# A four-layer graph network on one core: layer 2 reassociated, one operation for the last layer's coefficients, new bank plan and orders

## The chip, the cores and the metric

The kernel runs on one core of one Trainium2 chip. The metric is the device time of one launch in microseconds (us). One launch computes eight independent graphs, one after another.

A core has a matrix engine (TensorE, PE in the rows; its weight loads are PEld) that writes into PSUM, eight banks of 128 x 512 f32, and three engines for elementwise work: VectorE (DVE), ScalarE (ACT) and GpSimd (POOL). SyncE (SP) issues most DMAs. Each engine works through its own instructions in order, and they wait for each other by semaphores.

## The reference

Eight graphs (B) of 1024 nodes (N) and 256 features (D). Every layer adds to x what it computes from h, the rectified layernorm of x:

```
h = relu(layernorm(x));  x = x + L0(h, adj);  h = relu(layernorm(x));  x = x + L1(h, adj) ; ... L2, L3

L0: weight = adj * exp((h Wq.T + bq) (h Wk.T + bk).T);  weight /= row sum;  out = weight (h Wv.T + bv)
L1: out = (adj h) w
L2: agg = adj h / max(row sum of adj, 1e-6);  out = relu([h, agg] W.T)
L3: Xw = h Wv + bv;  sj = Xw aw[:D];  si = Xw aw[D:]
    a = adj * exp(leaky_relu(sj[None, :] + si[:, None] + ab, 0.2));  transition = a / (row sum of a + 1e-12)
    out = relu(h Wk0 + transition h Wk1 + transition transition h Wk2 + biases)
```

The rectifiers of L2 and L3 stand inside `out`. The text counts layers 1 to 4, the code L0 to L3.

## The kernel before

The 1024 nodes are eight blocks of 128 rows (`NB`), the 256 features two halves (`FB`), and a row of adj two chunks of 512 columns (`CH`). f32 operands are split for TensorE into a high and a low part in fp32r (`..._hi`, `..._lo`), and each product is three matmuls (`three`, L863 to L865): high by high, high by low, low by high. The split costs a copy on ScalarE (the high part) and a subtraction on VectorE (the low part).

Each layer begins, block by block, with `stats` (VectorE), `rstds` (POOL, three operations), `norm` (ScalarE: h), `tr` (TensorE, two transposes of h), `ht` (the split of the transposed h, ScalarE and VectorE) and `pj` (TensorE: h times the layer's weights), followed by `right` (the split of the projection).

- Layer 1: a score tile of 128 x 512 (`score`, two banks), exp on ScalarE (`expo`), times adj on VectorE (`product`, M in the steps below), copy on ScalarE (`p_split`), subtraction on VectorE (`p_split`, L below), and `weigh`, which adds the tile's part to the four accumulators of this chunk. Sixteen tiles t; two consecutive ones share one of the two adj buffers. Beside them adj itself is split into `a_hi` and `a_lo` for the layers after (`adj_hi` on ScalarE, `split_adj` on VectorE, A below). SP refills an adj buffer when both its products and its split are done (`freed`, L286). The order in the loop on VectorE is product(t+1), p_split(t), and after each odd t split_adj (L804 to L811).
- Layer 2: adj (h w), that is, first `pj` with w, then `agg` over eight blocks. The sum has two more columns, one of them ones, whose result is the row sum of adj.
- Layer 3: `agg` with the projected h, times the reciprocal of that sum (`divide2`, `res2`).
- Layer 4: `right3`, `si_row` and `si_copy` bring sj and si into place; `leaky` (two operations of 128 x 512 on VectorE per pair of tiles), `exp3` (ScalarE), `product3` (VectorE, one of 128 x 1024), `w_split` (ScalarE copy, VectorE subtraction), `weighed` (TensorE, V in the orders). `gh` computes h times [Wk1, Wk0] (G), `g1_copy` copies it, `divide` (D0) and `res3a` (Y) finish the first sum, and `agg` runs a second time (L3B) with its result. In that time layernorm and score matrices (`t_product`) of the next graph are made.

From layer 2 on the order of every engine's work is written out as strings, such as `BLOCKS_PE`, `WEIGHTS_DVE`; a letter is a step and the digit its block or tile. PSUM banks are given by small functions (`tr_bank`, `pj_bank`, `j % ACCS`).

Of the kernel before, what the change touches and what calls it, by code (L numbers as in the profile page):

```python
# [60 lines left out]
BLOCKS_DVE = ("X0 S0 X1 S1 X2 S2 H0 X3 S3 H1 X4 S4 R0 H2 R1 X5 S5 H3 X6 S6 R2 H4 R3 X7 S7 H5 R4 H6 R5 "
              "H7 R6 R7 Q0")
# [4 lines left out]
WEIGHTS_PE = ("O4 T0 O5 T1 J0 O6 T2 J1 I0 T3 J2 T4 I1 O7 J3 I2 T5 I3 G0 J4 G1 T6 J5 I4 T7 J6 G2 I5 J7 "  # L67
              "G3 I6 G4 I7 G5 V0 G6 V1 V2 V3 G7 V4 V5 V6 V7")
WEIGHTS_ACT = ("N0 H0 N1 N2 H1 R0 N3 H2 R1 N4 H3 R2 N5 H4 R3 N6 C0 N7 H5 G0 R4 H6 E0 H7 G1 R5 R6 E1 W0 "
               "G2 R7 E2 C1 W1 G3 E3 G4 W2 E4 G5 W3 E5 W4 E6 G6 W5 E7 W6 G7 W7 K0 K1 K2 K3")  # L70
# [20 lines left out]
def gnn_program(nc, x_d, adjT_d, Wq_d, Wk_d, bq_d, bk_d, WvT_d, bv_d, w1_d, w2_d,
                wv3T_d, bv3_d, aw_d, ab_d, wk2_d, wk10_d, bk3_d, out_d):
    ctx = ExitStack()
    with ctx:
# [139 lines left out]

        def pj_bank(l, j):
            if l == 0:
                return (6, 7)[j % 2]
            return 6 if j % 2 == 0 or (l == 1 and j < BPC) else 4

        def last_use(bank, l, j):  # L240

            q = l * NB + j
            return next((p + 1 for p in range(q - 1, -1, -1) if bank(*divmod(p, NB)) == bank(l, j)), 0)
# [879 lines left out]
```

## Time and profile before

| | |
|---|---|
| median of 3 runs | 1595.21 us (1593.71 to 1595.26) |
| the profiled execution | 1591.38 us, span 1589.6 us |
| granted TensorE clock, mean | 0.999 |
| PE busy | 1551.3 us (98%), 11164 matmuls |
| DVE busy | 1047.4 us (66%), 2470 instructions |
| ACT busy | 789.0 us (50%), 1649 instructions |
| POOL busy | 402.1 us (25%), 888 instructions |
| DMA | 88.92 MB, mean 56 GB/s |

Busy is the union of an engine's records over the span. A matmul's record is longer than the step from its start to the next start, since matmuls overlap. The graphs follow each other at 195 us; the rows below are of the fifth one, whose first score starts at 813.98 us, but for one group from the end of the fourth and one from the start-up.

### The profile page before, as it was taken

To read this page: it belongs to the slowest core of one execution; us is meant where nothing else is said; L and a number is where in the kernel's file an instruction comes from. 1 tells how busy PE (TensorE), PEld (TensorE's weight loads), DVE (VectorE), ACT (ScalarE), POOL (GpSimd) and SP (SyncE) were. 2 spreads that over 40 slices of the span, in tenths; PEclk is the share of its full clock that TensorE was granted. 3 is DMA by queue.
4 is the path that set the end of the run, shared out by engine and by line. 5 is a ranking of instruction groups with operands and counts; after the bars stand their busy time and mean duration, and the time that the engine had idled before them with its cause. 6 is when DMAs were issued, how large, how long until landed. Compare 5 with 4: busy or idle time off the path is not lost.

```text
span 1589.6 us, 29234 instructions
## 1 busy us (share of the span) xinstructions
PE 1551.3 (98%) x11164; PEld 1444.5 (91%) x11164; DVE 1047.4 (66%) x2470; ACT 789.0 (50%) x1649; POOL 402.1 (25%) x888
## 2 busy tenths in 40 slices
PE   6999999999999999999999999999999999999999
PEld 5899998999989999899998999989999899998998
DVE  5655957559575586746867478674775738766484
ACT  4543736347363473534635355453654537455371
POOL 6122141222312222132322224122250222502211
PEclk9999999999999999999999999999999999999999
DMA  4210302103121031210211102120121201212021
GB/s 133 80 54 1 107 27 80 54 1 107 41 67 54 1 107 40 67 54 15 93 54 55 53 28 81 54 86 22 42 75 58 94 1 56 65 54 67 1 70 38
DMA packets 54986, 88.92 MB, mean 56 GB/s; under 512 B 3392, under 2 KB 21440, under 8 KB 54848
## 3 DMA queue, kind: packets, MB, share of 16 engines
q1 hardware_dynamic: 53472, 85.87, 16.7%
q8 instruction: 90, 1.47, 0.4%
q10 hardware_dynamic: 1376, 1.18, 0.3%
q14 instruction: 48, 0.39, 0.1%
HBM read 78.65 MB, written 8.39 MB: 55 GB/s over the span
## 4 chain that ended last, share of the span: by engine, by line
PE 65%; DVE 19%; DMA 5%; issue 5%; ACT 4%; POOL 2%; ACTq 0%; DVEq 0%; SPq 0%
PE ps L863 21%; PE ps L864 20%; PE ps L865 20%; DMA adj_in<-adjT_dram 5%; PE ps L875 3%; DVE a_work L732 3%; DVE a_lo L725 3%; DVE a_lo L747 2%; DVE a_work L741 2%; DVE p_lo L717 2%; DVE p_work L713 1%; ACT a_work L521 1%; POOL nmr L355 1%; POOL rstd L353 1%; DVE bn L608 1%
## 5 line engine op out<-in xcount | busy, mean ns | idle before, releaser
L863 PE MATMUL ps<-r_hi,a_hi 128*128 128x256 f32 (+1 forms) x2048 | 587.3, 287 | 5.5 <-DVE x L649 2.4
L865 PE MATMUL ps<-r_hi,a_lo 128*128 128x256 f32 (+1 forms) x2048 | 576.3, 281 | 0.0
L864 PE MATMUL ps<-r_lo,a_hi 128*128 128x256 f32 x2048 | 576.2, 281 | 0.0
L863 PEld LDWEIGHTS ps<-r_hi,a_hi 128*128 128x128 f32 x2048 | 385.6, 188 | 15.9 <-issue 11.7
L864 PEld LDWEIGHTS ps<-r_lo,a_hi 128*128 128x128 f32 x2048 | 387.5, 189 | 3.4
L865 PEld LDWEIGHTS ps<-r_hi,a_lo 128*128 128x128 f32 x2048 | 386.6, 189 | 0.0
L351 POOL TENSOR_SCALAR ve<-mv 128x1 f32<-128x1 f32 x248 | 47.7, 192 | 1076.3 <-DVE mv L610 1069.6
L453 ACT ACTIVATE h<-x,nmr,rstd 128x256 f32<-128x256 f32 x192 | 116.2, 606 | 205.5 <-POOL nmr L355 203.7
L614 DVE TENSOR_TENSOR ht_lo<-ps,ht_hi 128x256 fp32r<-128x256 f32 x256 | 106.9, 418 | 156.7 <-ACT ht_hi L458 156.3
L458 ACT CAST ht_hi<-ps 128x256 fp32r<-128x256 f32 x256 | 94.9, 373 | 140.0 <-PE ps L875 139.9
L863 PE MATMUL ps<-r_hi,p_hi 128*128 128x258 f32 x512 | 148.9, 291 | 13.1 <-DVE p_lo L717 12.7
L713 DVE TENSOR_TENSOR p_work<-p_work,adj_in 128x512 f32<-128x512 f32 x128 | 88.4, 691 | 102.3 <-DMA adj_in<-adjT_dram 50.1
L623 DVE TENSOR_TENSOR r_lo<-ps,r_hi 128x256 fp32r<-128x256 f32 x192 | 80.3, 418 | 105.7 <-ACT r_hi L474 105.7
L353 POOL TENSOR_TENSOR rstd<-ve,minus_half 128x1 f32<-128x1 f32 x248 | 140.8, 568 | 20.7
L505 ACT ACTIVATE p_work<-ps,g 128x512 f32<-128x512 f32 x128 | 88.0, 687 | 116.3 <-PE ps L865 115.1
L865 PE MATMUL ps<-r_hi,p_lo 128*128 128x258 f32 x512 | 144.3, 282 | 0.0
L864 PE MATMUL ps<-r_lo,p_hi 128*128 128x256 f32 x512 | 144.1, 282 | 0.0
L474 ACT CAST r_hi<-ps 128x256 fp32r<-128x256 f32 x256 | 99.3, 388 | 73.8 <-PE ps L865 73.8
L863 PEld LDWEIGHTS ps<-r_hi,p_hi 128*128 128x128 f32 x512 | 96.3, 188 | 31.5 <-DVE p_lo L717 26.9
L863 PE MATMUL ps<-ht_hi,t_hi 128*128 128x512 f32 x256 | 101.3, 396 | 0.8 <-DVE t_lo L758 0.8
L864 PE MATMUL ps<-ht_lo,t_hi 128*128 128x512 f32 x256 | 100.4, 392 | 0.0
L865 PE MATMUL ps<-ht_hi,t_lo 128*128 128x512 f32 x256 | 100.1, 391 | 0.0
(122 smaller groups left out, 3251.9 us busy)
## 6 DMA issues: line engine op xcount, KB each, us to landing
adj_in<-adjT_dram SPq DMA_DIRECT2D x128, 512.0 KB, 3.7
out_dram<-x SPq DMA_DIRECT2D x15, 512.0 KB, 3.0
x_in<-x_dram SPq DMA_DIRECT2D x7, 1024.0 KB, 5.7
x_in<-x_dram SPq DMA_DIRECT2D x4, 256.0 KB, 5.3
w_raw<-w_dram SPq DMA_DIRECT2D x1, 512.0 KB, 7.2
wk_raw<-wk_dram SPq DMA_DIRECT2D x1, 512.0 KB, 8.0
bk_raw<-bk_dram SPq DMA_DIRECT2D x1, 384.0 KB, 8.4
wk_raw<-wk_dram ACTq DMA_DIRECT2D x1, 256.0 KB, 3.8
```

The costliest lines, as they stand in the source:

```text
L351: gp.tensor_scalar(ve[:, j:j + 1], mv[:, j, 1:2], LN_EPS, 1.0, ALU.add, ALU.mult).then_inc(ve_done, 1)
L353: gp.tensor_tensor(rstd[:, j:j + 1], ve[:, j:j + 1], minus_half[:], ALU.pow).then_inc(rstd_done, 1)
L453: sc.activation(h[:, (q - 1) % HRING], src[:, j], ACT.Relu, bias=nmr[:, j:j + 1], scale=rstd[:, j:j + 1]).then_inc(h_done, 1)
L458: sc.copy(ht_hi[:, :, blk(j)], ps[:, tr_bank(l, j), 0:D].rearrange("p (a n) -> p a n", a=FB)).then_inc(hthi_done, 1)
L474: sc.copy(r_hi[k][:, j, 0:D], ps[:, pj_bank(l, j), 0:D]).then_inc(rhi_done, 1)
L505: sc.activation(p_work[:, t % RING], ps[:, S_BANK + t % 2], ACT.Exp, bias=g[:, m:m + 1]).then_inc(exp_done, 1)
L614: ve_.tensor_tensor(ht_lo[:, :, blk(j)], ps[:, tr_bank(l, j), 0:D].rearrange("p (a n) -> p a n", a=FB), ht_hi[:, :, blk(j)].bitcast(F32), ...
L623: ve_.tensor_tensor(r_lo[k][:, j, 0:D], ps[:, pj_bank(l, j), 0:D], r_hi[k][:, j, 0:D].bitcast(F32), ALU.subtract).then_inc(rlo_done, 1)
L713: ve_.tensor_tensor(p_work[:, t % RING], p_work[:, t % RING], adj, ALU.mult).then_inc(mul_done, 1)
L863: mm(out, a_hi_, b_hi, start=first, stop=False)
L864: mm(out[:, 0:b_lo.shape[-1]], a_hi_, b_lo, start=False, stop=False)
L865: return mm(out, a_lo_, b_hi, start=False, stop=last)
```

## The change

**Layer 2** becomes (adj h) w. h is split as it is (`h_split`: ScalarE copy, VectorE subtraction, both from SBUF), is the stationary operand of `agg1`, and adj the moving one with 512 columns; the result is (adj h) transposed, in four banks (halves c of the nodes, f of the features). `at_split` splits it from PSUM into `ht_hi`, `ht_lo`, and `out1` multiplies by w, block by block. Layer 2 has no transposes and no `pj` any more, and no column of ones: the row sum of adj is made in layer 3, whose sum is two columns wider, and `res2` makes its reciprocal, for blocks 0 to 3 together and then for each.

**Layer 4**: exp is taken twice as one would without the rectifier, once of 0.8 si + sj on 128 x 512 and once of 0.2 sj on a column (`esj`), and one VectorE operation per tile takes the larger of the two and multiplies by adj. `leaky` is gone, `product3` is two operations of 512 columns in place of one of 1024; `mul3_done` counts tiles and no longer pairs.

**Banks**: `ACC_BANK` names the bank of each accumulator by layer; the second chunk of layer 1 takes 6, 7, 0, 1, so that layer 2 may begin in 2 and 3. New waits follow from it, among them: `weighed(4)` waits for all eight `g1_copy`, `exp3` waits for layer 3's sums before it writes over their operand.

**Orders**: all of them are new, and layer 1's, which were loops, are strings now. DMAs for wv, bv and wv3 move from ScalarE's queue to SP's; adj 0 and adj 1 come after wv and the attention weights there.

The diff, cut (layer 1's and layer 2's orders, and the last layer's, in full for the engines that matter):

```diff
+ENDS_DEG = {0: BPC, **{j: j + 1 for j in range(BPC, NB)}}
+ACC_BANK = {L0: (0, 1, 2, 3, 6, 7, 0, 1), L2: (0, 1, 2, 3, 4, 0, 1, 2), L3A: (0, 1, 2, 3, 4, 5, 6, 7),
+            L3B: (0, 1, 2, 3, 4, 6, 0, 1)}
+FIRST_LAYER_PE = ("J0 J1 S0 J2 S1 J3 S2 J4 S3 J5 W0 S4 J6 J7 W1 S5 W2 W3 S6 S7 W4 S8 S9 W5 W6 W7 S10 S11 S12 W8 W9 W10 "
+                  "S13 W11 S14 S15 a0 W12 W13 a1 W14 W15 a2")
+FIRST_LAYER_DVE = ("R0 R1 M0 R2 R3 M1 L0 A0 R4 R5 L1 M2 M3 A1 L2 L3 M4 L4 M5 R6 R7 A2 M6 M7 L5 L6 L7 A3 M8 A4 x0 s0 x1 "
+                   "L8 M9 M10 s1 L9 L10 x2 M11 A5 L11 M12 M13 B0 x3 s2 M14 L12 s3 L13 L14 B1 B2 A6 M15 L15 A7 B3")
+BLOCKS_PE = ("b0 a3 b1 b2 c4 d4 c5 d5 c6 d6 c7 d7 b3 e4 P0 P1 e5 P2 P3 f4 f5 T0 f6 e6 e7 f7 T1 J0 T2 P4 P5 P6 P7 "
+             "T3 J1 J2 F0 J3 T4 T5 F1 J4 F2 F3 J5 T6 T7 F4 J6 J7 F5 F6 F7")
+BLOCKS_DVE = ("x4 x5 s4 x6 s5 s6 x7 s7 B4 B5 B6 B7 A0 A1 X0 X1 S0 S1 X2 S2 X3 S3 H0 A2 A3 X4 X5 H1 H2 S4 S5 R0 H3 "
+              "X6 X7 R1 S6 S7 H4 R2 R3 R4 H5 H6 H7 R5 R6 R7")
+WEIGHTS_PE = ("O4 O5 T0 T1 O6 J0 T2 T3 J1 O7 T4 J2 I0 J3 G0 I1 I2 I3 T5 T6 G1 G2 J4 T7 J5 J6 I4 I5 J7 I6 G3 I7 G4 "
+              "G5 G6 V0 G7 V1 V2 V3 V4 V5 V6 V7")
+WEIGHTS_ACT = ("N0 N1 H0 H1 N2 N3 H2 R0 H3 N4 R1 N5 H4 R2 R3 N6 G0 H5 H6 C0 N7 E0 R4 H7 R5 R6 W0 R7 G1 G2 G3 C1 E1 "
+               "E2 W1 W2 E3 G4 E4 W3 G5 W4 E5 G6 G7 W5 E6 E7 W6 W7 K0 K1 K2 K3")
+WEIGHTS_DVE = ("X0 S0 X1 S1 X2 X3 S2 S3 X4 H0 H1 X5 S4 S5 H2 X6 H3 S6 R0 X7 H4 S7 H5 H6 R1 R2 P0 R3 H7 R4 R5 R6 R7 "
+               "W0 P1 P2 W1 W2 P3 P4 W3 W4 P5 D0 Y0 W5 P6 P7 Y1 W6 Y2 Y3 W7")
+FIRST_PE = "M0 M1 T0 b0 b1 T1 o0 T2 T3 T4 J0 T5 t0 T6 T7 t1 J1 t2 t3 c0 c1"
+FIRST_DVE = "S0 S1 S2 S3 S4 M0 S5 S6 S7 M1 C0 B0 H0 G0 H1 H2 H3 H4 H5 H6 H7 t0 t1 t2 t3 V0"
...
+            def h_split(i, l, j):
+                dve.wait_ge(rhi_done, i * LNS + NB + j + 1)
+                ve_.tensor_tensor(r_lo[1][:, j, 0:D], h[:, (NB + j) % HRING], r_hi[1][:, j, 0:D].bitcast(F32),
+                                  ALU.subtract).then_inc(rlo_done, 1)
+
+            def at_split(i, k):
+                c, f = divmod(k, 2)
+                dve.wait_ge(athi_done, i * 4 + k + 1)
+                ve_.tensor_tensor(ht_lo[:, f, chunk(c)], ps[:, AT_BANKS[k]], ht_hi[:, f, chunk(c)].bitcast(F32),
+                                  ALU.subtract).then_inc(atlo_done, 1)
...
             def exp3(i, v):
...
+                if v < NV // 2:
+                    act.wait_ge(sj_done, i * NB + mb.stop)
+                    sc.activation(esj[:, mb], sj[:, mb], ACT.Exp, scale=0.2).then_inc(esj_done, 1)
                 for m in range(mb.start, mb.stop):
-                    act.wait_ge(leaky_done, i * NT + 2 * v + m - mb.start + 1)
-                    sc.activation(a_work[:, m, n], a_work[:, m, n], ACT.Exp,
-                                  bias=sj2[:, m:m + 1]).then_inc(e3_done, 1)
+                    sc.activation(a_work[:, m, n], si8[:, n], ACT.Exp, bias=sj[:, m:m + 1]).then_inc(e3_done, 1)
...
             def product3(i, v):
...
-                ve_.tensor_tensor(a_work[:, mb, n], a_work[:, mb, n], adj_in[:, v % 2],
-                                  ALU.mult).then_inc(mul3_done, 1)
-
-            def leaky(i, v):
...
+                dve.wait_ge(esj_done, i * BPC + v % BPC + 1)
                 for m in range(mb.start, mb.stop):
-                    ve_.tensor_scalar(a_work[:, m, n], si8[:, n], sj8[:, m:m + 1], 0.0,
-                                      ALU.add, ALU.max).then_inc(leaky_done, 1)
+                    dve.wait_ge(e3_done, i * NT + 2 * v + m - mb.start + 1)
+                    ve_.scalar_tensor_tensor(out=a_work[:, m, n], in0=a_work[:, m, n], scalar=esj[:, m:m + 1],
+                                             in1=adj_in[:, v % 2, m - mb.start], op0=ALU.max,
+                                             op1=ALU.mult).then_inc(mul3_done, 1)
...
+            def agg1(i, c, f, m):
...
+                pe.wait_ge(alo_done, i * NV + NV // 2 * c + m // 2 + 1)
+                pe.wait_ge(rlo_done, i * LNS + NB + m + 1)
+                last = three(ps[:, AT_BANKS[2 * c + f]], r_hi[1][:, m, blk(f)], r_lo[1][:, m, blk(f)],
+                             a_hi[:, m, chunk(c)], a_lo[:, m, chunk(c)], m == 0, m == NB - 1)
...
+            def out1(i, j):
...
+                for fb in range(FB):
+                    last = three(ps[:, OUT1_BANKS[j % 2], 0:D], ht_hi[:, fb, blk(j)], ht_lo[:, fb, blk(j)],
+                                 w1[0][:, fb], w1[1][:, fb], fb == 0, fb == FB - 1)
...
+                elif v == NV // 2:
+                    pe.wait_ge(g1_done, i * NB + NB)
```

In these strings, on TensorE: J is pj, S score, W weigh, a and b are agg1 for the first and second half of the nodes (both halves of the features), c, d, e, f one half each, P is out1, T tr, F and O parts of agg, I si_row, G gh, V weighed, o the bias product of the start, t t_product. On VectorE: M, L, A as above, x and X residuals, s and S stats, B h_split, A in BLOCKS at_split, H ht, R right, P product3, W w_split, D divide, Y res3a; B in FIRST is the bias product's operands. On ScalarE N is norm, E exp3, W w_split, G g1_copy, C si_copy.

## Rows read from the trace of the kernel before

**Rows 1.** Windows of one graph: length, busy us (records) by engine, clock, DMA share

```profile
951.00:977.00 26.00, 25.60 (x202) 24.92 (x202) 24.97 (x46) 18.16 (x29) 3.61 (x9) 1.00 0.42 137
...
sum 195.00, PE 192.56 PEld 179.60 DVE 130.50 ACT 98.52 POOL 49.16; mean PE 32.09 PEld 29.93 DVE 21.75 ACT 16.42 POOL 8.19
```

**Rows 2.** Timeline of PE, a last layer's second sum: start, us, line, operands, shape

```profile
787.47 0.28 PE L864 MATMUL ps<-r_lo,a_hi 128*128 128x256 f32 x1
...
788.66 0.28 PE L865 MATMUL ps<-r_hi,a_lo 128*128 128x256 f32 x1
788.79 0.38 PE L875 MATMUL ps<-ident,h 128*128 128x128 f32 x2
...
789.12 0.28 PE L864 MATMUL ps<-r_lo,a_hi 128*128 128x256 f32 x1
```

**Rows 3.** Timeline of PE, the first two score tiles of a graph

```profile
814.20 0.39 PE L864 MATMUL ps<-ht_lo,t_hi 128*128 128x512 f32 x1
...
816.50 0.39 PE L865 MATMUL ps<-ht_hi,t_lo 128*128 128x512 f32 x1
```

**Rows 4.** Timeline of PE around late starts; brackets: idle before, its releaser

```profile
851.06 0.39 PE L865 MATMUL ps<-ht_hi,t_lo 128*128 128x512 f32 x1
852.18 0.39 PE L863 MATMUL ps<-r_hi,p_hi 128*128 128x258 f32 x1 [0.73 <-DVE p_lo L717]
...
870.17 0.36 PE L863 MATMUL ps<-r_hi,a_hi 128*128 128x258 f32 x1 [0.31 <-DVE x L649]
...
933.01 0.28 PE L865 MATMUL ps<-wk_hi,ht_lo 128*128 128x258 f32 x1
933.41 0.44 PE L875 MATMUL ps<-ident,h 128*128 128x128 f32 x2
...
950.63 0.40 PE L865 MATMUL ps<-wk_hi,ht_lo 128*128 128x512 f32 x1
951.14 0.36 PE L863 MATMUL ps<-r_hi,a_hi 128*128 128x258 f32 x1
...
968.70 0.36 PE L863 MATMUL ps<-r_hi,a_hi 128*128 128x258 f32 x1 [0.29 <-DVE a_lo L747]
```

**Rows 5.** Timeline of DVE, first layer in the middle

```profile
836.00 1.22 DVE L725 TENSOR_TENSOR a_lo<-adj_in,a_hi 128x1024 fp32r<-128x1024 f32 x1
...
840.92 0.69 DVE L713 TENSOR_TENSOR p_work<-p_work,adj_in 128x512 f32<-128x512 f32 x1 [2.12 <-DMA adj_in<-adjT_dram]
...
842.14 1.22 DVE L725 TENSOR_TENSOR a_lo<-adj_in,a_hi 128x1024 fp32r<-128x1024 f32 x1
```

**Rows 6.** Timeline of DVE in the last layer's weighs

```profile
954.68 1.22 DVE L732 TENSOR_TENSOR a_work<-a_work,adj_in 128x1024 f32<-128x1024 f32 x1
...
956.95 0.88 DVE L741 TENSOR_SCALAR a_work<-si,sj 128x512 f32<-128x512 f32 x2
957.75 1.22 DVE L732 TENSOR_TENSOR a_work<-a_work,adj_in 128x1024 f32<-128x1024 f32 x1
```

**Rows 7.** Timeline of ACT in the last layer's weighs

```profile
954.85 1.50 ACT L521 ACTIVATE a_work<-a_work,sj 128x512 f32<-128x512 f32 x2
956.09 0.74 ACT L531 COPY terms<-ps 128x512 f32<-128x512 f32 x1
...
957.53 1.49 ACT L521 ACTIVATE a_work<-a_work,sj 128x512 f32<-128x512 f32 x2
```

**Rows 8.** Timeline of POOL, one block's layernorm; then beside a VectorE split

```profile
873.59 0.19 POOL L351 TENSOR_SCALAR ve<-mv 128x1 f32<-128x1 f32 x1
...
874.52 0.26 POOL L355 TENSOR_SCALAR nmr<-mv,rstd 128x1 f32<-128x1 f32 x1
...
973.60 0.75 POOL L355 TENSOR_SCALAR nmr<-mv,rstd 128x1 f32<-128x1 f32 x1
...
973.56 1.40 DVE L692 TENSOR_TENSOR r_lo<-terms,r_hi 128x256 fp32r<-128x256 f32 x4
```

**Rows 9.** Timeline of PE in the start-up

```profile
23.94 0.90 PE L859 MATMUL ps<-bb,ones 128*128 128x2 f32 x4 [3.57 <-DVE bb L781]
```

More of the change, by code:

```diff
@@ L37 @@
 RW = D + 2
-ACCS = 4
 S_BANK = 4
@@ L61 @@
[L61 to L70, printed above, removed]
@@ L232, in tr_bank, with bank_of, steps_of @@
                 return (5, 4)[j % 2]
-            return 7 if j % 2 == 0 or (l == 1 and j < BPC) else 5
+            if l == 2 and j < BPC:
+                return (0, 1)[j % 2]
+            return ((5, 7) if l == NEXT else (7, 5))[j % 2]
         def pj_bank(l, j):
-            if l == 0:
+            if l == 0 or (l, j) == (2, 1):
                 return (6, 7)[j % 2]
[L238 to L243, printed above, removed]
+            return (6, 4)[j % 2]
+        NEXT = 4
+        AT_BANKS, OUT1_BANKS = (2, 3, 4, 5), (2, 3)
         T_BANKS = (7, 5, 7, 5)
         T_FIRST = (0, 1, 0, 1)
-        SI_BANKS = (0, 1)
-        GH_BANKS = (2, 3, 7, 6, 5, 4, 7, 6)
-        NEXT = 4
+        SI_BANKS = (3, 0)
+        SI_FREE = (L2 + 4, L2 + 6)
+        GH_BANKS = (1, 2, 7, 6, 5, 4, 7, 6)
+        GH_FREE = (L2 + 7, L2 + 8)
         def term(which, j):
             return terms[:, which + j // BPC, j % BPC]
-        def bank_of(k):
-            return slice(k.start % ACCS, k.start % ACCS + k.stop - k.start)
+        def bank_of(a, k):
+            return slice(ACC_BANK[a][k.start], ACC_BANK[a][k.start] + k.stop - k.start)
+        def steps_of(order):
+            return ((step[0], int(step[1:])) for step in order.split())
         def blk(j):
@@ L547, in _ @@
             for i in range(B):
-                if i > 0:
-                    right(i, 0, 0)
-                    right(i, 0, 1)
-                expo(i, 0)
-                adj_hi(i, 0)
-                for t in range(NT):
-                    if t + 1 < NT:
-                        expo(i, t + 1)
-                    if t == 0:
-                        right(i, 0, 2)
-                    p_split(i, t)
-                    if t % 2 == 1 and t + 1 < NT:
-                        adj_hi(i, (t + 1) // 2)
-                    if t < 5:
-                        right(i, 0, t + 3)
-                    for what, j in AFTER.get(t, ()):
-                        what(i, 1, j)
-                for l, order in ((1, TAIL_ACT), (2, BLOCKS_ACT), (3, WEIGHTS_ACT)):
-                    for what, j in order.split():
-                        steps[what](i, l, int(j))
+                for what, j in steps_of(FIRST_LAYER_ACT):
+                    if i > 0 or what != "R" or j > 1:
+                        first[what](i, j)
+                for what, j in BLOCKS_ACT.split():
+                    steps[what](i, 1 if what == "N" else 2, int(j))
+                for what, j in WEIGHTS_ACT.split():
+                    steps[what](i, 3, int(j))
                 for what, j in LAST_ACT.split():
@@ L908, in agg @@
+                width = D if a == L3B else RW
+                last = three(ps[:, ACC_BANK[a][j], 0:width], a_hi[:, m, blk(j)], a_lo[:, m, blk(j)],
                              r_hi[k][:, m, 0:width], r_lo[k][:, m, 0:D], m == 0, m == NB - 1)
@@ L979, in run @@
                         weighed(i, j)
+                    elif what in "ab":
+                        for half in range(2):
+                            agg1(i, "ab".index(what), half, j)
+                    elif what in "cdef":
+                        agg1(i, *divmod("cdef".index(what), 2), j)
+                    elif what == "P":
+                        out1(i, j)
                     else:
```

293 lines of the change are left out of this document (155 added, 138 removed).

## Prediction

> **What bounds the kernel now.** I read the windows of one graph first. From one graph's first score to the next it takes 195.0 us, and TensorE is busy for 192.56 of them [rows 1]; matmuls overlap, so the busy time says only that TensorE hardly rests. What a matmul really takes is the step between two starts. In the sums over adj ten steps of 256 columns take 788.66 - 787.47 = 1.19 us, 0.119 each [rows 2]; in the scores ten steps of 512 columns take 816.50 - 814.20 = 2.30 us, 0.230 each [rows 3]. Two transposes between such steps lengthen 788.66 to 789.12 to 0.46 us where two steps would be 0.24: a pair costs 0.22 us [rows 2]. So the time is TensorE's work plus its stalls, and I looked for steps that are too long. At 851.06 the next start comes 1.12 us later where 0.23 is due: 0.89 lost, waiting for p_lo from VectorE; four us later the same again, and the earlier weighs lose some 0.1 each: 2.0 in all. The first matmul of the second layer, at 870.17, idles 0.31 by its bracket, and a record of 0.28 outlasts its step of 0.12 by 0.16, so 0.47 is lost; in the same way 0.45 at 968.70, in the last layer's weighs. Between these, five waits lose 1.3 (the first: 933.41 - 933.01 = 0.40 where 0.12 is due, the last: 951.14 - 950.63 = 0.51 where 0.23 is due) [rows 4]. Together 4.2 us per graph.
>
> Two stages make these stalls. In the first layer VectorE's order puts split_adj (A) behind the next product (M) and p_split (L), and the two adj buffers are refilled only after A: from one A to the next is 842.14 - 836.00 = 6.14 us, of which M waits 2.12 for the transfer [rows 5]. TensorE needs less for such a pair of tiles, 12 x 0.230 + 24 x 0.119 = 5.6, so the loop over the transfer sets the pace. In the last layer VectorE is busy for 24.97 of 26 us [rows 1]: product and split together take 956.95 - 954.68 = 2.27 and the two leaky operations 957.75 - 956.95 = 0.80 [rows 6], 3.07 per pair against 24 x 0.119 = 2.86 on TensorE.
>
> **TensorE's work.** Layer 2 as (adj h) W1 takes h itself, normed but not transposed, as stationary operand. It removes 8 pairs of transposes, 8 x 0.22 = 1.76 us, and 192 matmuls of 256 or 258 columns, 192 x 0.119 = 22.85; it adds 96 of 512, 96 x 0.230 = 22.08. The 48 of W1 are as many and as wide as those of the projection they replace. The column of ones moves from layer 2 to layer 3: 128 matmuls are two columns narrower there and 128 wider here, nothing net. So -1.76 - 0.77 = -2.5 us per graph, -20 in eight. The bound of the second term: from 0 (if a wide step took twice a narrow one) to what stands there.
>
> The Trainium skill, TensorE: Matmul & The Clock Gate, section "Wait — 56ns, not 53.3ns?", gives N / 2.4 GHz and some 2.5 ns for a step; the rows show 0.119 and 0.230, 12 and 17 ns over N / 2.4 GHz. By that rule the wide form would save 0.3 us and not 0.77 per graph, and the sum would be 4 us smaller.
>
> **The first layer's stalls.** The new VectorE order has A directly after the pair's second M. Between A and the first M that needs the refilled buffer now stand M, L and more of other tiles. M and L take 842.14 - 840.92 = 1.22, 0.61 each [rows 5]. The tightest place is L11 M12 M13 B0 x3 s2 behind A5: 3 x 0.61 and, for three operations on half the columns or little more, some 1.3: 3.1 us against 3.8 from A's end (836.00 + 1.13, half of the 2.27 of rows 6) to M at 840.92. M14, which waits there, also waits for exp 14, and that for score 14 on TensorE, which comes later in the order. So the transfer is off the path, and what is late next is VectorE itself: per graph in this stage 16 M and L (19.5), 8 A (9.0), 8 right-hand splits, 4 residuals, 4 stats, 3 new splits B (some 9): 38 of some 54 us. TensorE now has a0 to a2 of the next layer to put between weighs 11 to 15. I take 0.3 us for what is left of 2.0; bounds 0 and 2.0. The handover's 0.47 goes too: after the last weigh stand b0 a3 b1 b2 (and a2), none of which needs the second half of x.
>
> **The handover to layer 2.** New wait: c4 needs block 4's h split, that is x4, its stats, three POOL operations, norm, copy on ScalarE, split on VectorE. Queued behind c4 is all of TensorE. Cover: a2 b0 a3 b1 b2, 5 x 6 x 0.230 = 6.9 us. The chain: x4 x5 and s4 some 1.6, POOL 874.52 + 0.26 - 873.59 = 1.2 [rows 8], two norms and a copy some 1.5, the split 0.3: 4.7. Cover left 2.2 us. After that POOL gives a block in 1.2 to 1.3 and TensorE takes one in 6 x 0.230 = 1.38 us. So nothing, with 2.2 us of room; when it is gone, TensorE waits block by block.
>
> **The last layer.** leaky and the product become one operation of two streams and 512 columns, which I price like M, 0.61: two are 1.22 where leaky and product were 0.80 and 1.13. VectorE needs 1.22 + 1.13 = 2.35 per pair, under TensorE's 2.86. Were each 0.2 slower, 2.75, still under it; below 0.40, half of leaky, nothing speaks for it. ScalarE's exponentials no longer wait for leaky: a pair 956.09 - 954.85 = 1.24, the copies G and W together 957.53 - 956.09 = 1.44 [rows 7], 2.7 per pair at most, four small exponentials (esj) are new, under 0.5 each, before the weighs start; so ScalarE is next, with 0.2 us to spare per pair. New waits: weigh 4 waits for all eight g1 copies; ahead of the last stand 4 W, 3 E, 4 G = 9.5 us on ScalarE, and weighs 0 to 3 and G7 on TensorE take 12.8: covered by 3. VectorE's D0 waits for weigh 3 to end, and W5, P6, P7, W6 queue behind it: D0 and Y0 0.85, W5 1.13 end 2.0 after it, weigh 5 starts 2.86 after it; P6 P7 Y1 W6 end 6.0 after it, weigh 6 could start at 5.7: 0.25 lost in place of 0.45. For the five waits of 1.3 ahead of the weighs I see other orders with the same hops, and more work of TensorE between them: I keep 0.75.
>
> **Sum.** Stalls after: 0.3 + 0.25 + 0.75 + 0.3 for what I don't see = 1.6; before 4.2; -2.6 per graph. With -2.5 of work -5.1, eight graphs -41. In the start-up TensorE waits 3.57 us for the bias product [rows 9] because its operations stand late in VectorE's order; they now stand before the first splits, so the wait comes earlier and costs the first score matrices some of it: -1.5, bounds 0 and -4. The DMAs moved from ScalarE's queue to SP's put wv and the attention weights ahead of adj 0 and adj 1, whose data TensorE needs 20 us later: 0. The profiled execution has 1591.38 (span 1589.6): 1591.4 - 42.5 = 1549; the median of the runs shown is 3.8 above it, so 1553.
>
> **Rivals.** (1) The stalls stay: work falls by 20 us, but the rewritten orders have as many waits as the old, 4.2 per graph. For it: 195 us of five in-order queues, of which I followed few hops to 0.3 us. Against it: both causes, the transfer loop and leaky, are gone. 1595.2 - 20 = 1575. (2) Everything is regained, nothing new waits: -2.5 - 3.9 and -4: 1540. (3) No change: new waits of 5 us per graph, one lost cover for each stage (2.2 at c4, 0.2 per pair on ScalarE): 1595. (4) Slower: POOL holds up the new chain. The second layer's splits B now read two SBUF operands on VectorE, where the old ones read PSUM, and such a split is where POOL's nmr took 0.75 us instead of 0.26 (973.60; VectorE was splitting terms against r_hi, both in SBUF) [rows 8]: 0.49 more. If that hits POOL operations of blocks 4 to 7 of layer 2 and 0 to 3 of layer 3, 24 in all, it is 11.8 us; past 2.2 of cover 9.6 stall, 4.5 more than is saved: 1595 + 36 = 1631. It decides from 7.3 us, 15 of the 24 hit. Against it: the residuals and stats that run beside most of them read one SBUF operand.
>
> The Trainium skill, SBUF — State Buffer, section "Who interferes with whom", says that a DVE instruction with two SBUF inputs contends with a GpSimd instruction that reads SBUF, and that the later one waits for the whole of the other. The 0.75 agrees with it.
>
> **Chances.** Forecast (1546 to 1562) 0.50; rival 1 0.27; rival 2 0.07; rival 3 0.07; rival 4 0.09. Measurement tells 0.2% (3 us) from no change. Faster 0.84, same 0.07, slower 0.09. The range for 8 in 10 leaves out rival 4 and half of 2 and 3: 1543 to 1582.
>
> **What would show it.** In the profile of the changed kernel: period of a graph 190 us; no VectorE M that waits 2 us for adj_in in mid-layer; steps of 0.230 in (adj h); VectorE well under 24 of 26 us in the last layer's weighs; TensorE's one clear wait there at weigh 6; none at c4. I am wrong if TensorE waits for the h split of layer 2 (rival 4), if ScalarE is busy without a break while TensorE waits for wlo (rival 3), or if waits for p_lo stay at 2 us per graph (rival 1).

## The result and the profile after

The changed kernel takes 1531.75 us (median, 1531.73 to 1531.90), the kernel before, run beside it, 1594.46 (1593.10 to 1595.26): ratio 0.9612, 95% interval 0.9600 to 0.9624. It is faster by 62.7 us, and the forecast of 1553 with its range from 1543 is wrong: the sign holds, the gain is half as large again as the forecast's 42.

| | before | after |
|---|---|---|
| median | 1594.46 us | 1531.75 us |
| the profiled execution (span) | 1591.38 (1589.6) | 1531.73 (1529.9) |
| a graph in the middle, first score to first score | 195.0 us | 188.2 us |
| PE busy, matmuls | 1551.3 (98%), 11164 | 1509.8 (99%), 10268 |
| DVE busy | 1047.4 (66%) | 993.2 (65%) |
| POOL busy | 402.1 (25%) | 423.4 (28%) |

The chain of work that ended last, from the page of before, and then from the page of after: shares of the span by engine.

```profile
PE 65%; DVE 19%; DMA 5%; issue 5%; ACT 4%; POOL 2%; ACTq 0%; DVEq 0%; SPq 0%
```

```profile
PE 94%; DVE 4%; issue 1%; DMA 1%; ACT 1%; SPq 0%; POOL 0%; DVEq 0%; ACTq 0%; POOLq 0%
```

The end was set by TensorE for 65% of the time and through VectorE and a transfer for most of the rest; now TensorE alone sets nearly all of it. The windows of one graph after (layer 1, layer 2 with the start of 3, the rest of 3, the last layer's weighs, its second sum; columns as in [rows 1]):

```profile
782.65:836.00 53.35, 53.35 (x344) 48.63 (x343) 40.54 (x79) 30.95 (x53) 8.48 (x12) 1.00 0.21 70
836.00:880.00 44.00, 44.00 (x252) 38.11 (x251) 19.89 (x55) 17.24 (x42) 12.81 (x36) 1.00 0.14 49
...
913.00:943.00 30.00, 29.31 (x236) 28.69 (x235) 26.20 (x53) 19.94 (x34) 5.93 (x16) 1.00 0.39 123
...
sum 188.20, PE 187.51 PEld 173.34 DVE 123.36 ACT 99.04 POOL 51.66; mean PE 37.50 PEld 34.67 DVE 24.67 ACT 19.81 POOL 10.33
```

TensorE is busy without a gap but in the fourth window, where 0.69 us are missing. They are one stall, at weigh 6; the timeline of PE there answers to the last lines of [rows 4]:

```profile
932.44 0.28 PE L877 MATMUL ps<-r_hi,a_lo 128*128 128x258 f32 x1
933.41 0.36 PE L875 MATMUL ps<-r_hi,a_hi 128*128 128x258 f32 x1 [0.69 <-DVE a_lo L775]
933.61 0.28 PE L876 MATMUL ps<-r_lo,a_hi 128*128 128x256 f32 x1
```

The step to 933.41 is 0.97 where 0.12 is due, 0.85 lost, and the next, to 933.61, is 0.20, 0.08 too long again. VectorE's timeline shows why:

```profile
927.06 0.16 DVE L711 SCALAR_TENSOR_TENSOR den<-esi,ps 128x4 f32<-128x4 f32 x1 [1.77 <-PE ps L877]
...
927.87 1.22 DVE L775 TENSOR_TENSOR a_lo<-a_work,a_hi 128x1024 fp32r<-128x1024 f32 x1
929.00 2.74 DVE L768 SCALAR_TENSOR_TENSOR a_work<-a_work,esj,adj_in 128x512 f32<-128x512 f32 x4
931.65 0.48 DVE L719 SCALAR_TENSOR_TENSOR terms<-ps,rden,terms 128x256 f32<-128x256 f32 x1
932.04 1.22 DVE L775 TENSOR_TENSOR a_lo<-a_work,a_hi 128x1024 fp32r<-128x1024 f32 x1
```

D0 waits 1.77 us for weigh 3 to end; W5, P6, P7, Y1 and W6 queue behind it. Every other step of this graph is within 0.12 us of its due length. In the first layer VectorE's products no longer wait for a transfer, but for exp alone (answering to [rows 5]):

```profile
818.83 0.69 DVE L746 TENSOR_TENSOR p_work<-p_work,adj_in 128x512 f32<-128x512 f32 x1 [0.58 <-ACT p_work L536]
819.44 1.22 DVE L758 TENSOR_TENSOR a_lo<-adj_in,a_hi 128x1024 fp32r<-128x1024 f32 x1
```

### The profile page after: what moved, and what is told of

It reads as the page before. It is cut to its first block, busy times and chain, and to the rows that moved or that the text cites. A ratio compares the mean times of both kernels' runs of the same rounds, so it can differ in the third digit from the quotient of the medians.

```text
span 1529.9 us, 27361 instructions
## 1 busy us (share of the span) xinstructions
PE 1509.8 (99%) x10268; PEld 1394.1 (91%) x10268; DVE 993.2 (65%) x2318; ACT 793.5 (52%) x1649; POOL 423.4 (28%) x888
## 4 chain that ended last, share of the span: by engine, by line
PE 94%; DVE 4%; issue 1%; DMA 1%; ACT 1%; SPq 0%; POOL 0%; DVEq 0%; ACTq 0%; POOLq 0%
PE ps L875 31%; PE ps L877 30%; PE ps L876 30%; PE ps L893 3%; DVE a_work L768 2%; DVE a_lo L775 1%; PE ps L1070 0%; DMA adj_in<-adjT_dram 0%; DMA x_in<-x_dram 0%; PE ps L849 0%; DVE terms L719 0%; ACT a_work L559 0%; ACT a_hi L564 0%; DVE bn L631 0%; ACT terms L568 0%
## 5 line engine op out<-in xcount | busy, mean ns | idle before, releaser
L875 PE MATMUL ps<-r_hi,a_hi 128*128 128x258 f32 (+1 forms) x1536 | 438.8, 286 | 5.5 <-DVE a_lo L775 5.5
L877 PE MATMUL ps<-r_hi,a_lo 128*128 128x258 f32 (+1 forms) x1536 | 432.0, 281 | 0.0
L876 PE MATMUL ps<-r_lo,a_hi 128*128 128x256 f32 x1536 | 432.0, 281 | 0.0
L875 PEld LDWEIGHTS ps<-r_hi,a_hi 128*128 128x128 f32 x1536 | 289.1, 188 | 9.3 <-issue 6.9
L876 PEld LDWEIGHTS ps<-r_lo,a_hi 128*128 128x128 f32 x1536 | 290.4, 189 | 2.3
L877 PEld LDWEIGHTS ps<-r_hi,a_lo 128*128 128x128 f32 x1536 | 290.2, 189 | 0.0
L371 POOL TENSOR_SCALAR nmr<-mv,rstd 128x1 f32<-128x1 f32 x248 | 94.7, 382 | 25.7
L875 PE MATMUL ps<-a_hi,r_hi 128*128 128x512 f32 x256 | 101.6, 397 | 0.0
L877 PE MATMUL ps<-a_hi,r_lo 128*128 128x512 f32 x256 | 100.9, 394 | 0.0
L876 PE MATMUL ps<-a_lo,r_hi 128*128 128x512 f32 x256 | 100.6, 393 | 0.0
```

The lines of the kernel that those rows point to most:

```text
L371: gp.tensor_scalar(nmr[:, j:j + 1], mv[:, j, 0:1], rstd[:, j:j + 1], -1.0, ALU.mult, ALU.mult).then_inc(nmr_done, 1)
L875: mm(out, a_hi_, b_hi, start=first, stop=False)
L876: mm(out[:, 0:b_lo.shape[-1]], a_hi_, b_lo, start=False, stop=False)
L877: return mm(out, a_lo_, b_hi, start=False, stop=last)
```

## The experiments

The theory was that the work taken away is worth 20 us and that the rest is stalls, made in the first layer by VectorE's late split of adj and in the last by VectorE's load. Rivals: the work is worth much more than its rows say; or the stalls have other causes than these two. The kernel before took 1593.7 to 1594.5 us (medians) beside all of these runs, so they stand against 1531.75 directly.

| run | us | against the changed kernel (or before) |
|---|---|---|
| e2_narrow: (adj h) in 256 columns | 1535.44 | +3.7 |
| e3_transposes: eight more pairs per graph | 1545.66 | +13.9 |
| e1_split_late: A late again | 1582.37 | +50.6 |
| e7_a_last: a0 to a2 behind the weighs | 1549.84 | +18.1 |
| e12_old_last: last layer's old orders | 1607.54 | +75.8 |
| e4_leaky: old arithmetic | 1539.40 | +7.7 |
| e9_leaky_later: the same, placed otherwise | 1556.18 | +24.4 |
| e5_divide_later | 1524.33 | -7.4 |
| e10_both: and another start-up | 1524.33 | -7.4 |
| before with A early (e6) | 1594.70 | before: +0.7, ratio 0.9995 to 1.0015 |
| before with A early, residuals ahead (e11) | 1595.73 | before: +2.0, ratio 1.0002 to 1.0021 |
| before with the new arithmetic (e8) | 1597.19 | before: +3.2, ratio 1.0013 to 1.0032 |

**What the work is worth.** Two runs put back the work that layer 2 lost.

```diff
-                last = three(ps[:, AT_BANKS[2 * c + f]], r_hi[1][:, m, blk(f)], r_lo[1][:, m, blk(f)],
-                             a_hi[:, m, chunk(c)], a_lo[:, m, chunk(c)], m == 0, m == NB - 1)
+                for k in range(2):
+                    n, bank = slice(c * CH + k * D, c * CH + (k + 1) * D), ps[:, AT_BANKS[2 * c + f], k * D:(k + 1) * D]
...
```

> The changed kernel with (adj h) as two matmuls of 256 columns in the place of each one of 512: 192 per graph and weight loads for each, the same sums and banks. By the prediction's rows (0.119 and 0.230 for a step) it costs 0.6 to 0.8 us per graph, 5 to 6 us in all: 1537 to 1538. By the Trainium skill, TensorE: Matmul & The Clock Gate, section 'Wait - 56ns, not 53.3ns?', 0.3 us per graph, some 2 us: 1534. If the wide form saved much more than was priced (the rival for where the unforecast 20 us came from), it costs over 15 us: 1547 or more.

```diff
 def out1(i, j):
...
+                for fb in range(FB):
+                    nc.tensor.transpose(ps[:, OUT1_BANKS[j % 2], D + fb * P:D + (fb + 1) * P], ident[:], ident[:])
```

> The changed kernel with two transposes more ahead of each output block of layer 2 (of the unit matrix, into columns of the bank that nobody reads): eight pairs per graph, as many as the change took away, and no wait comes with them. By the row of before a pair costs 0.22 us: 8 x 8 x 0.22 = 14 us, 1546. If a pair costs TensorE more than its own time where it breaks a run of matmuls (the rival for where the unforecast 20 us came from), say 0.3 to 0.5 each: 19 to 32 us, 1551 to 1564.

The narrow form costs 3.7 us, 0.46 per graph, between the two prices that were set against each other (0.77 by the rows, 0.3 by the rule): the rows' term was 0.3 too large. A stretch of PE's timeline in the sum, of after and then of e2_narrow:

```profile
845.89 0.39 PE L875 MATMUL ps<-a_hi,r_hi 128*128 128x512 f32 x1
...
849.10 0.40 PE L877 MATMUL ps<-a_hi,r_lo 128*128 128x512 f32 x1
```

```profile
846.00 0.28 PE L932 MATMUL ps<-a_hi,r_hi 128*128 128x256 f32 x1
...
849.92 0.28 PE L932 MATMUL ps<-a_hi,r_hi 128*128 128x256 f32 x1
```

Fourteen wide steps take 3.21 us, 0.229 each, thirty-three narrow ones 3.92, 0.1188 each: by these alone 192 and 96 differ by 0.8 us. But the stretch of after has its shorter wide steps. Over a whole graph in the middle the 96 wide ones take 22.33 us, 0.2326 each, and the 192 narrow ones 22.83, 0.1189 each: 0.50, close to the 0.46 measured. The forecast's 0.230 for a wide step, read in the scores, was a little short. The pairs of transposes cost 13.9 us for a forecast of 14: 0.217 each. Its timeline shows the price in two pieces:

```profile
867.43 0.38 PE L943 MATMUL ps<-ident 128*128 128x128 f32 x2
867.57 0.36 PE L875 MATMUL ps<-w_hi,ht_hi 128*128 128x256 f32 x1
867.77 0.28 PE L876 MATMUL ps<-w_lo,ht_hi 128*128 128x256 f32 x1
```

0.14 for the two, and 0.20 in place of 0.12 for the first step behind them. Together the work is worth 17.6 us; the other 45 are not work.

**The first layer.** Three runs move A, or what stands around it.

```diff
-FIRST_LAYER_DVE = ("R0 R1 M0 R2 R3 M1 L0 A0 R4 R5 L1 M2 M3 A1 L2 L3 M4 L4 M5 R6 R7 A2 M6 M7 L5 L6 L7 A3 M8 A4 x0 s0 x1 "
-                   "L8 M9 M10 s1 L9 L10 x2 M11 A5 L11 M12 M13 B0 x3 s2 M14 L12 s3 L13 L14 B1 B2 A6 M15 L15 A7 B3")
+FIRST_LAYER_DVE = ("R0 R1 M0 R2 R3 M1 L0 R4 R5 L1 M2 A0 M3 L2 L3 M4 A1 L4 M5 R6 R7 M6 M7 L5 A2 L6 L7 M8 A3 x0 s0 x1 "
+                   "L8 M9 M10 s1 L9 A4 L10 x2 M11 L11 M12 A5 M13 B0 x3 s2 M14 L12 s3 L13 A6 L14 B1 B2 M15 L15 A7 B3")
```

> The changed kernel with one thing undone: in the first layer's VectorE order every split of adj (A) stands again behind the next pair's first product (M) and the p split (L), as the loop of before had it; nothing else moves. Theory (the first layer's stalls came from the loop transfer - M - L - A - transfer): M waits some 2 us for adj_in again, the period of a graph grows by 2.0 to 3.3 us from 188.2, the run takes 16 to 26 us more than 1531.7 (1548 to 1558), and the times of its runs spread by more than the 0.2 us of the changed kernel's, since a transfer is on the path. Rival (the stalls went because TensorE's own order has a0 to a2 between the late weighs, or because of the banks): nothing comes back, 1532 to 1534.

The direction is the theory's, the size twice to three times what it gave: 50.6 us. VectorE waits for adj_in again, and TensorE behind it (DVE, then PE):

```profile
832.03 1.29 DVE L746 TENSOR_TENSOR p_work<-p_work,adj_in 128x512 f32<-128x512 f32 x2 [1.71 <-DMA adj_in<-adjT_dram]
...
846.52 0.69 DVE L746 TENSOR_TENSOR p_work<-p_work,adj_in 128x512 f32<-128x512 f32 x1 [0.90 <-DMA adj_in<-adjT_dram]
```

```profile
838.56 0.28 PE L877 MATMUL ps<-r_hi,p_lo 128*128 128x258 f32 x1
840.88 0.50 PE L875 MATMUL ps<-ht_hi,t_hi 128*128 128x512 f32 x1 [2.04 <-ACT p_work L536]
```

TensorE's new order runs scores and weighs in groups, and a late tile holds up a whole group: 2.20 are lost here, and 0.56, 1.20 and 1.27 at three more places of this graph. The times of its runs spread by 1.0 us, but so do those of e2_narrow (1.2), so the spread says nothing on the transfer.

```diff
-                    if t % 2 == 1:
+                    if t % 2 == 0:
                         split_adj(i, t // 2)
```

> The kernel before with one change in the first layer's loop on VectorE: split_adj of a pair of tiles follows the pair's second product at once, one tile earlier than it did. Theory (the transfer loop makes the 2.0 us of stalls ahead of the weighs, and each late start makes the next step some 0.1 longer, 0.5 in all): 2.0 to 2.5 us per graph less, 16 to 20 us: 1574 to 1578. Rival (that loop needs TensorE's new order with a0 to a2 between the weighs as well): 0 to 5 us less, 1589 to 1594.

The theory fails here. The transfer is off the path (every M of mid-layer waits for exp alone) and nothing is gained. At the change of chunks A now stands ahead of the residuals, and TensorE waits for them, since before's second chunk sums in the banks that they read (DVE, then PE):

```profile
846.10 1.22 DVE L725 TENSOR_TENSOR a_lo<-adj_in,a_hi 128x1024 fp32r<-128x1024 f32 x1
...
847.45 1.66 DVE L649 SCALAR_TENSOR_TENSOR x<-ps,rden,x_in 128x256 f32<-128x256 f32 x4
```

```profile
846.54 0.40 PE L865 MATMUL ps<-ht_hi,t_lo 128*128 128x512 f32 x1
848.08 0.36 PE L863 MATMUL ps<-r_hi,p_hi 128*128 128x258 f32 x1 [1.14 <-DVE x L649]
```

```diff
+                    if t == NB:
+                        for j in range(BPC):
+                            res0(i, j)
                     if t % 2 == 0:
                         split_adj(i, t // 2)
```

> The kernel before with split_adj one tile earlier, and at the change of chunks the four residuals ahead of it. With the first alone TensorE waited 1.14 us for the residuals there, since the split now stood in front of them, and 0.4 and 0.7 at two later weighs; nothing was gained. Theory (each late weigh of before has its own cause in VectorE's order, and they show one by one): the first of these goes, the two others stay or grow: 0.6 to 1.2 us per graph less, 1585 to 1590. Rival (what is regained at one place is lost at the next, whatever stands first, since TensorE's loop has only two scores ahead of a weigh): 1592 to 1596.

The rival's outcome: that wait shrinks to 0.17, and the next weigh loses 1.03 instead, because A and a block's stats now stand ahead of its product and split:

```profile
851.07 0.40 PE L865 MATMUL ps<-ht_hi,t_lo 128*128 128x512 f32 x1
852.34 0.39 PE L863 MATMUL ps<-r_hi,p_hi 128*128 128x258 f32 x1 [0.86 <-DVE p_lo L717]
```

From the first score to the end the traces of e6 and e11 take 1558.6 and 1558.7 us, that of before 1558.3. So moving A, or A and the residuals, regains nothing in before. What it lacks, I take it, is work for TensorE, whose loop has two scores ahead of a weigh and nothing else; that the norms in ScalarE's order hold it up (on them see the next section) is a rival that no run tests by itself. That the filler matters the changed kernel shows from its side:

```diff
-                  "S13 W11 S14 S15 a0 W12 W13 a1 W14 W15 a2")
+                  "S13 W11 S14 S15 W12 W13 W14 W15 a0 a1 a2")
```

> The changed kernel with the second layer's a0, a1 and a2 put behind the last weigh on TensorE, where they no longer stand between weighs 11 to 15. Theory (A's early place alone takes the transfer off the path): 0 to 0.3 us per graph, 1531 to 1534. Rival (the filler between the last weighs covers VectorE's p split): TensorE waits for p_lo at weighs 12 to 15, 1 to 2 us per graph: 1540 to 1548.

```profile
840.78 0.28 PE L877 MATMUL ps<-r_hi,p_lo 128*128 128x258 f32 x1
842.02 0.38 PE L875 MATMUL ps<-r_hi,p_hi 128*128 128x258 f32 x1 [0.97 <-DVE p_lo L750]
```

The timeline of PE shows the second of two stalls. It costs 18.1 us, 2.3 per graph: 0.98 at weigh 12 (835.30 to 836.51), 1.13 here, at weigh 15, and a long step behind each. So the changed kernel needs both, the early A (e1) and the filler (e7).

**The last layer.** One run undoes the arithmetic, one does it alone in before.

```diff
-               ... H4 S7 H5 H6 R1 R2 P0 R3 H7 R4 R5 R6 R7 W0 P1 P2 W1 W2 P3 P4 W3 W4 P5 D0 Y0 W5 ...
+               ... H4 S7 H5 H6 R1 L0 R2 P0 R3 L1 H7 R4 R5 R6 R7 W0 L2 P1 L3 P2 W1 W2 L4 P3 L5 P4 W3 W4 L6 P5 L7 D0 Y0 W5 ...
```

> The changed kernel with the last layer's old arithmetic (two leaky operations of 128 x 512 on VectorE per pair of tiles, exp in place, one product of 1024), the leaky operations put into the new VectorE order one pair ahead of the product that needs them; all else as changed. Theory (VectorE's 3.07 us per pair against TensorE's 2.86 made the last layer's stalls): TensorE waits for w_lo in the weighs again, 1.5 to 3 us per graph more, 12 to 24 us: 1544 to 1556. Rival (the stalls of the last layer went because of the new orders and more work of TensorE between the weighs): 1532 to 1536.

> The kernel before with the last layer's new arithmetic alone: exp of 0.8 si + sj from ScalarE, four small exponentials of 0.2 sj, and one VectorE operation per tile that takes the larger and multiplies by adj; VectorE's order as it was without the leaky steps. Theory (VectorE's load makes the last layer's stalls, 0.45 at the weighs and most of the 1.3 of five waits ahead of them, each with a longer step behind it): 1 to 2 us per graph less, 8 to 16 us: 1578 to 1586. Rival (the order of the steps makes them): 0 to 5 us less, 1589 to 1594.

Here the theory falls on both sides. In before the new arithmetic gains nothing: 3.2 us slower (from the first score to the end its trace takes 1560.5 us, before's 1558.3); four of the five waits ahead of the weighs are still there, 0.27 to 0.37 each, and weigh 6 loses 0.62 (972.49 to 973.23) in place of 0.45. In after the old one costs 7.7 us, less than the theory's 12 to 24 and more than the rival's 4, and not in the weighs: the stall at weigh 6 is shorter (938.40 to 938.99, 0.47 lost). The loss is ahead of them, where H7 now stands behind the leaky operations and the exponentials:

```profile
912.11 0.38 PE L1074 MATMUL ps<-ident,r 128*128 128x128 f32 x2
913.45 0.39 PE L879 MATMUL ps<-wk_hi,ht_hi 128*128 128x258 f32 x1 [0.96 <-DVE ht_lo L636]
```

So I put both behind H7:

```diff
-  ACT  ... C0 N7 E0 R4 H7 R5 ...      DVE  ... H5 H6 R1 L0 R2 P0 R3 L1 H7 R4 R5 R6 R7
+  ACT  ... C0 N7 R4 H7 E0 R5 ...      DVE  ... H5 H6 R1 R2 R3 H7 L0 R4 L1 P0 R5 R6 R7
```

> The changed kernel with the last layer's old arithmetic, as in the run with the leaky operations, but with the first exponentials and leaky operations behind H7 on ScalarE and VectorE. In that run 1.1 us per graph went at one place ahead of the weighs, where TensorE's last projection waited for H7 behind the leaky operations and the exponentials, and the stall at weigh 6 was shorter, not longer. Theory (what leaky costs in the new orders is that one hop, and VectorE's load in the weighs costs nothing): 1531 to 1534, and no wait ahead of the weighs. Rival (the load itself costs, and the wait moves into the weighs): 1538 to 1546.

24.4 us, outside both. The wait has only moved to the last transposes of the coefficients' row, whose copy stands behind those exponentials on ScalarE; weigh 6 loses 0.86, as in after. In three of the eight graphs TensorE's clock falls as well behind this wait (last section):

```profile
918.86 0.27 PE L1074 MATMUL ps<-ident,r 128*128 128x128 f32 x1
920.80 0.32 PE L1074 MATMUL ps<-ident,r 128*128 128x128 f32 x1 [1.68 <-ACT r L499]
```

In neither run does a pair of 3.07 us on VectorE against 2.86 on TensorE make a wait in the weighs that after does not have; before them it costs what it holds up. With D0's wait out of the way, as in e5_divide_later below, the old arithmetic was not run. Then the orders of that layer alone:

```diff
-WEIGHTS_PE = ("O4 O5 T0 T1 O6 J0 T2 T3 ... G5 G6 V0 G7 V1 V2 V3 V4 V5 V6 V7")
+WEIGHTS_PE = ("O4 T0 O5 T1 J0 O6 T2 J1 ... G5 V0 G6 V1 V2 V3 G7 V4 V5 V6 V7")
...
```

> The changed kernel with the orders of TensorE, ScalarE and VectorE in the last layer as they were before, the leaky steps taken out of VectorE's; the new arithmetic, layers 1 to 3 and the banks stay as changed. Theory (the new orders of the last layer took the five waits ahead of the weighs, 1.3 us per graph and the long steps behind them, and not the new arithmetic or the layers before): these waits come back, the stall in the weighs is again some 0.5 in place of 0.85: 1 to 1.8 us per graph more, 1540 to 1546. Rival (the waits went because layer 3 now delivers its blocks otherwise): 1528 to 1534.

75.8 us, more than the whole change brings. The five waits ahead of the weighs are back, as the theory has it (at 933.24, 937.82, 941.95, 944.33 and 952.10; 0.28, 0.29, 1.22, 0.27 and 0.37 lost, the third with more than before). But the largest loss is new: under the new bank plan weigh 4 waits for the copy of G7, and the old order of ScalarE has that copy behind W6 (PE, then ACT). Another 1.40 is lost at 922.77, where transposes wait for h from ScalarE, and 2.5 at half clock (last section). Together that is some 10 us, what this graph is longer by (198.1 against 188.2).

```profile
966.79 0.40 PE L878 MATMUL ps<-wk_hi,ht_lo 128*128 128x512 f32 x1
970.83 0.58 PE L876 MATMUL ps<-r_hi,a_hi 128*128 128x258 f32 x1 [3.65 <-ACT terms L569]
```

```profile
969.25 1.04 ACT L565 CAST a_hi<-a_work 128x1024 fp32r<-128x1024 f32 x1 [3.77 <-DVE a_work L769]
970.20 0.58 ACT L569 COPY terms<-ps 128x512 f32<-128x512 f32 x1
```

**What is left.** The one stall of after, at weigh 6:

```diff
-               "W0 P1 P2 W1 W2 P3 P4 W3 W4 P5 D0 Y0 W5 P6 P7 Y1 W6 Y2 Y3 W7")
+               "W0 P1 P2 W1 W2 P3 P4 W3 W4 P5 W5 D0 Y0 P6 P7 W6 Y1 Y2 Y3 W7")
```

> The changed kernel with one VectorE order of the last layer turned: W5 ahead of D0 and Y0, and W6 ahead of Y1. The one clear stall of TensorE that is left per graph is 0.85 us and a step 0.08 too long behind it, at weigh 6, where W6 waits behind D0, which waits for weigh 3 to end. Theory: W6 then ends before TensorE wants it, and the second sum's operand from Y0 is still in time: 0.93 x 8 = 7.4 us less, 1524 to 1525. Rival (another hop, Y0 or the exponentials, is as late as W6): under 2 us, 1530 to 1532.

```profile
924.03 0.15 DVE L711 SCALAR_TENSOR_TENSOR den<-esi,ps 128x4 f32<-128x4 f32 x1
```

1524.33 us: D0 no longer waits, TensorE has no wait left in the weighs, and the 7.4 us saved are the 0.85 with the long step behind it, eight times. This kernel is faster than both, 0.9563 of before (0.9546 to 0.9580).

```diff
-FIRST_PE = "M0 M1 T0 b0 b1 T1 o0 T2 T3 T4 J0 ..."     FIRST_DVE = "S0 S1 S2 S3 S4 M0 S5 S6 S7 M1 C0 B0 H0 G0 H1 H2 ..."
+FIRST_PE = "M0 M1 T0 b0 b1 T1 T2 T3 o0 T4 J0 ..."     FIRST_DVE = "S0 S1 S2 S3 S4 S5 S6 S7 M0 H0 M1 H1 C0 B0 G0 H2 ..."
```

> The changed kernel with W5 ahead of D0 and W6 ahead of Y1 as before (1524.3), and in the start-up the bias product behind the fourth pair of transposes on TensorE, with VectorE's statistics of all eight blocks ahead of the weight product's splits and the first two splits of h ahead of the bias. TensorE idles 3.0 us there for the bias. Theory (it now transposes two more blocks in that time): 1 to 3 us less, 1521.5 to 1523.5. Rival (the start is bound by the chain from the weight product's splits to the first scores, or TensorE's clock only rises later): 0 to 1 us, 1523.5 to 1525.

Nothing: the first score starts at 30.08 where it started at 29.79. The bias comes no earlier, because its three small operations on VectorE, now beside a long run of GpSimd, take four times as long (last section).

## Why the prediction was wrong in size

**The step that failed is the stalls' term**, "before 4.2 ... 1.6 after; -2.6 per graph". In the trace the middle graphs shrink by 6.86 us (195.05 to 188.19), 2.2 of it work (17.6 / 8): some 4.7 came from stalls and the steps around them. Three sizes make the difference of 2, and in the first layer the cause was misread as well:

- *The stall of before was priced by its own step alone.* The timeline of PE in before, behind the wait of 1.12 in [rows 4]:

```profile
852.18 0.39 PE L863 MATMUL ps<-r_hi,p_hi 128*128 128x258 f32 x1 [0.73 <-DVE p_lo L717]
852.40 0.28 PE L864 MATMUL ps<-r_lo,p_hi 128*128 128x256 f32 x1
```

  From 852.18 to 852.40 it is 0.22 where 0.12 is due. Each of the twelve late starts has such a step behind it, 0.08 to 0.11 longer; for those that follow transposes it belongs to their price, for the others it is 0.7 us per graph, 6 us in all, that the sum left out.
- *The first layer's stalls were put down to the wrong wait.* M does wait 2.12 for the transfer at 840.92 [rows 5], but the weigh behind it, at 842.27, starts only 0.11 late, with a step 0.10 too long after it. The two late starts that cost 0.89 and 0.78, at 852.18 and 856.10, come where M waits for exp alone, and in e6, where no M of mid-layer waits for the transfer, such late starts are still there. Ahead of the first VectorE works through residuals, stats and A. Ahead of the second, exp stands on ScalarE behind two norms that wait 0.90 and 0.67 for POOL, whose nmr takes 1.15 us beside M and L, in [rows 8] 0.26. POOL, ACT and DVE of before:

```profile
851.02 1.15 POOL L355 TENSOR_SCALAR nmr<-mv,rstd 128x1 f32<-128x1 f32 x1
```

```profile
852.21 0.60 ACT L453 ACTIVATE h<-x,nmr,rstd 128x256 f32<-128x256 f32 x1 [0.90 <-POOL nmr L355]
...
853.98 0.67 ACT L505 ACTIVATE p_work<-ps,g 128x512 f32<-128x512 f32 x1
```

```profile
854.75 0.69 DVE L713 TENSOR_TENSOR p_work<-p_work,adj_in 128x512 f32<-128x512 f32 x1 [2.08 <-ACT p_work L505]
```

  In e6 and e11 two of the norms there wait 2.54 and 1.61 us for nmr, and in after no exp of this stretch stands behind a norm that waits. That fits, but it is read from the orders: no run moves the norms alone.
- *The allowances were too large.* 0.3 for the weighs of layer 1, 0.75 for the five waits, 0.3 for the unseen: none of these is there. Weigh 6 has 0.85, not 0.25. So 0.93 with its long step stands in place of 1.6: 5 us in all.
- *The first and the last graph* gained more than the others: 8.6 us (197.00 to 188.36) and 7.5 (190.17 to 182.69, from the first score to the end). That is 2.4 us which the sum, eight times one graph, did not have.

And the median was put 3.8 us above the profile; after's median and profile agree, and before's median lies 3.1 above its own. Before's start-up varies: in the traces of e6, e8 and e11, which have the same one, the first score comes at 33.69 to 35.19 us, with a granted clock of 0.66 to 0.69 from 15 to 20 us, in the profiled before at 31.29, with 1.00 there. So the 3.1 are probably that; the runs of before without a trace don't show it. With the work's term, 2.4 us too large, these make 15 of the 21; the rest lies in steps that I did not trace.

Step by step:

- *Work, -2.5 per graph*: -2.2. The transposes are right (0.217 for 0.22), the wide form was worth 0.46 and not 0.77, since a wide step in it takes 0.2326 and not 0.230.
- *The Trainium skill, TensorE: Matmul & The Clock Gate, section "Wait — 56ns, not 53.3ns?"*, gave 0.3 for that form; the run lies between the two, nearer to the rule, though the steps in the trace (0.2326 and 0.1189 over a graph) don't follow it.
- *First layer, "so the transfer is off the path"*: true in after, but the reason was half of it. That "both causes, the transfer loop and leaky, are gone" does not carry the gain: moved alone, A gains nothing in before. In before the wait for the transfer had cost TensorE some 0.2 where it was longest. The forecast mentioned a0 to a2 in a clause; without them 18 us are gone.
- *Handover to layer 2, c4 without a wait*: right (44.00 busy of 44.00).
- *Last layer*: the chain to weigh 6 was worked out as 6.0 us and took 6.1 from D0's start (927.06) to W6's end (932.04 + 1.13); what was missed is that D0 starts 0.2 after weigh 4 (926.86) and that TensorE starts 0.24 after W6's end. The new operation takes 2.65 / 4 = 0.66, not 0.61: harmless. That VectorE's load made this layer's stalls is refuted for both kernels as they stand (e4, e8, e9).
- *Start-up, -1.5*: the first score comes at 29.69 instead of 31.29, -1.6. That the size fits is luck of these two executions: over nine traces with the new start-up the first score comes at 28.89 to 30.63, over four with the old one at 31.29 to 35.19. The wait for the bias is earlier and 3.0 long, as said.
- *Rival 2, everything regained, 1540*: the nearest, but its floor was the same 4.2 of stalls, so it was too high as well. *Rival 3* is what e12_old_last shows: the new banks without the new order cost a cover and more. *Rival 4* did not come: lengthened nmr operations are there, up to 1.35 us in the first layer and 0.77 in the second, but TensorE waits for none; its mechanism stood in before.

## What to carry to other kernels

Before you give a wait as the cause of a stall, look whether TensorE loses time where that wait is: the 2.12 of M's wait for the transfer cost it some 0.2. Price a stall by its own step and the one behind it. Look for the operation that waits for a far engine with others queued behind it (D0 here); moving it was worth the whole stall. Orders of five queues are not a sum of parts: three edits that each undo a part cost 50.6, 18.1 and 75.8 us, 144.5 together, out of a gain of 63, since they also make waits that before did not have, and three edits that do a part of it in the kernel before gained nothing. So a part's worth is known only within the order in which it will stand.
